# Graph network layers: where the folded products' weights, relu tiles and row sums are placed

## The diff under test

- Convolution 1's raw next weights (`Wc2`) are loaded into free columns of `H` after the last sparse product, and the fold reads them there; convolution 2's (`W_out`) and its bias and norm constants are loaded at that convolution's start.
- Relu tiles come back in pairs of two node tiles, in four slots of a pair each; for convolution 1 two of the slots lie in `H` and are loaded before the last quarter's store. Each relu quarter is stored in two halves. Only pairs from the ninth on wait for the last quarter's store.
- The row sums of the last quarters leave their places: three go between the last quarter's scalings and its statistics (convolution 1), four go into the later node stage (convolution 2 and the tail tile).

```diff
--- before.py
+++ after.py
@@ -260,6 +260,18 @@
         half16, row_c, row_f = (cols[:, k:k + 1] for k in (28, 29, 30))
         row_i = cols[:, 27:28].bitcast(I32)
         row_src = sq[:, 0:1].bitcast(I32)
+        w2_pre = Hf[:, 512:512 + M2 * C3]
+        NPR, P9 = (NT + 1) // 2, QCOL[3] // (2 * P)
+
+        def pair_slot(i, p, rows, m):
+            k, w_ = p % 4, 2 * m * P
+            if i == 1 and k < 2:
+                flat = Hf[0:rows, 1088 + w_ * k:1088 + w_ * (k + 1)]
+            else:
+                k -= 2 if i == 1 else 0
+                flat = Sflat[0:rows, w_ * k:w_ * (k + 1)]
+            return flat.rearrange("p (m n) -> p m n", m=m)
+
         merge_new, merge16 = wreg[:, 704:784], wreg[:, 1152:1232]
 
         names = """l_apart l_last_oh merge_ready third_done third_evac gate_zero in_gate in_small in_edges in_types in_x in_cw tables_tt tables_T t_onehot t_mm t_evac tn_stored
@@ -394,18 +406,22 @@
                 sp.dma_start(dinv_q[:, 0:QW[q]], DI_d[None, QCOL[q]:QCOL[q] + QW[q]].broadcast_to([P, QW[q]])).then_inc(s["dinv_in"], 16)
 
             def store_relu(i, q, dram, rows, m):
-                k0 = FE0[i] + 2 * m * (q + 1)
-                sp.wait_ge(s["fe_evac"], k0)
-                sp.dma_start(dram[:, :, QCOL[q]:QCOL[q] + QW[q]], rst[0:rows, 0:m, 0:QW[q]]).then_inc(s["r_stored"], 16)
-
-            def ring_tiles(i, dram, rows, m):
-                for t in range(NT):
-                    k = NT * (i - 1) + t
-                    if t >= 4:
-                        sp.wait_ge(s["cv_done"], NT * (i - 1) + t - 3)
-                    wd = min(P, NC - P * t)
-                    slot = Sflat[0:rows, (t % 4) * 512:(t % 4) * 512 + m * P].rearrange("p (m n) -> p m n", m=m)
-                    sp.dma_start(slot[:, :, 0:wd], dram[:, :, P * t:P * t + wd]).then_inc(s[f"ring{t % 4}"], 16)
+                hw = QW[q] // 2
+                for c in range(2):
+                    sp.wait_ge(s["fe_evac"], FE0[i] + (2 * q + c + 1) * m)
+                    sp.dma_start(dram[:, :, QCOL[q] + c * hw:QCOL[q] + (c + 1) * hw], rst[0:rows, 0:m, c * hw:(c + 1) * hw]).then_inc(s["r_stored"], 16)
+
+            def load_pair(i, p, dram, rows, m):
+                a_, b_ = 2 * P * p, min(NC, 2 * P * p + 2 * P)
+                sp.dma_start(pair_slot(i, p, rows, m)[:, :, 0:b_ - a_], dram[:, :, a_:b_]).then_inc(s[f"ring{p % 4}"], 16)
+
+            def load_pairs(i, p0, dram, rows, m):
+                for p in range(p0, NPR):
+                    if p == P9:
+                        sp.wait_ge(s["r_stored"], 128 * i)
+                    if p >= 4:
+                        sp.wait_ge(s["cv_done"], NT * (i - 1) + 2 * (p - 4) + 2)
+                    load_pair(i, p, dram, rows, m)
 
 
             sp.wait_ge(s["merge_ready"], 1)
@@ -421,25 +437,33 @@
                 dinv_quarter(1, q)
                 if q:
                     store_relu(1, q - 1, R2_d, R2, M2)
+            sp.wait_ge(s["spmm_done"], UNIT0[2])
+            sp.wait_ge(s["third_done"], 2)
+            sp.dma_start(w2_pre[0:R2, :].rearrange("p (m f) -> p m f", m=M2), d["Wc2"].rearrange("(m p) f -> p m f", m=M2)).then_inc(s["w2_in"], 16)
+            sp.wait_ge(s["r_stored"], 96)
+            load_pair(1, 0, R2_d, R2, M2)
+            load_pair(1, 1, R2_d, R2, M2)
             store_relu(1, 3, R2_d, R2, M2)
             quarter_used(sp, 1, 3)
-            sp.dma_start(w[0:R2, 0:M2 * C3].rearrange("p (m f) -> p m f", m=M2), d["Wc2"].rearrange("(m p) f -> p m f", m=M2)).then_inc(s["w2_in"], 16)
-            sp.wait_ge(s["r_stored"], 64)
+            load_pair(1, 2, R2_d, R2, M2)
+            load_pair(1, 3, R2_d, R2, M2)
             sp.dma_start(merge16, CM_d).then_inc(s["w1_in"], 16)
-            ring_tiles(1, R2_d, R2, M2)
+            load_pairs(1, 4, R2_d, R2, M2)
             for q in range(4):
                 dinv_quarter(2, q)
+                if q == 0:
+                    sp.wait_ge(s["cv_evac"], NT)
+                    sp.dma_start(w[0:R3, 0:M3 * C].rearrange("p (m f) -> p m f", m=M3), d["W_out"].rearrange("(m p) f -> p m f", m=M3)).then_inc(s["w3_in"], 16)
+                    for k, nm in enumerate(("b_out", "g_out", "be_out")):
+                        sp.dma_start(w[:, C3 + C * k:C3 + C * k + C], pb(nm)).then_inc(s["w3_in"], 16)
                 if q:
                     store_relu(2, q - 1, R3_d, R3, M3)
             store_relu(2, 3, R3_d, R3, M3)
             quarter_used(sp, 2, 3)
+            sp.wait_ge(s["r_stored"], 128 + 96)
+            load_pairs(2, 0, R3_d, R3, M3)
             sp.wait_ge(s["const_kept"], 16)
             sp.dma_start(ident16, ID_d).then_inc(s["ident_in"], 16)
-            sp.dma_start(w[0:R3, 0:M3 * C].rearrange("p (m f) -> p m f", m=M3), d["W_out"].rearrange("(m p) f -> p m f", m=M3)).then_inc(s["w3_in"], 16)
-            for k, nm in enumerate(("b_out", "g_out", "be_out")):
-                sp.dma_start(w[:, C3 + C * k:C3 + C * k + C], pb(nm)).then_inc(s["w3_in"], 16)
-            sp.wait_ge(s["r_stored"], 128)
-            ring_tiles(2, R3_d, R3, M3)
 
             sp.wait_ge(s["bn_aff"], 2)
             for k, nm in enumerate(("W_self1", "W_neigh1", "sb1", "W_self2", "W_neigh2", "sb2")):
@@ -887,15 +911,20 @@
 
                         v.tensor_tensor(S[:, gi, 0:QW[q]].rearrange("p (c w) -> p c w", c=2), ps[:, bank:bank + 2, 0:hw],
                                         dinv_q[:, 0:QW[q]].rearrange("p (c w) -> p c w", c=2), ALU.mult).then_inc(s["spmm_evac"], 1)
-                        out_degree(12 * (i - 1) + 3 * q + gi)
+                        if q < 3:
+                            out_degree(12 * (i - 1) + 3 * q + gi)
                     dve.wait_ge(s["third_done"], 2 * (i - 1) + q // 2 + 1)
                     for c in range(2):
                         r0, at = third_rows(q, c)
                         ins = v.tensor_tensor(S[r0:r0 + 32, 2, at:at + hw], ps[r0:r0 + 32, 7, 0:hw], dinv_q[r0:r0 + 32, c * hw:c * hw + hw], ALU.mult)
                     ins.then_inc(s["third_evac"], 1)
-                    out_degree(12 * (i - 1) + 3 * q + 2)
+                    if q < 3:
+                        out_degree(12 * (i - 1) + 3 * q + 2)
                     if q:
                         stats_of(i, q - 1, rows, m)
+                if i == 1:
+                    for t in (9, 10, 11):
+                        out_degree(t)
                 stats_of(i, 3, rows, m)
 
             def stats_of(i, q, rows, m):
@@ -927,10 +956,11 @@
                 dve.wait_ge(s["fold_mm"], i)
                 v.tensor_copy(wreg[:, m * F:(m + 1) * F], ps[:, 4, 0:F])
                 for mi in range(m):
-                    ins = v.tensor_scalar(wreg[0:rows, mi * F:(mi + 1) * F], wreg[0:rows, mi * F:(mi + 1) * F], sq[0:rows, mi:mi + 1], None, ALU.mult)
+                    raw_w = (w2_pre if i == 1 else wreg)[0:rows, mi * F:(mi + 1) * F]
+                    ins = v.tensor_scalar(wreg[0:rows, mi * F:(mi + 1) * F], raw_w, sq[0:rows, mi:mi + 1], None, ALU.mult)
                 ins.then_inc(s["fold_w"], 1)
                 dve.wait_ge(s["fold_w"], i)
-                dve.wait_ge(s["r_stored"], 64 * i)
+                dve.wait_ge(s["r_stored"], 128 * i)
                 dst = bigC3 if F == C3 else hA
                 for t in range(NT):
                     dve.wait_ge(s["cv_done"], NT * (i - 1) + t + 1)
@@ -947,7 +977,6 @@
             v.tensor_copy(wreg[:, 720 + 2 * C3 + P:720 + 3 * C3], merge16[:, 64:80]).then_inc(s["w1_ready"], 1)
             step(v.memset(Sflat[:, :], 0.0))
             feature_conv(2, R3, M3)
-            out_degree(NT - 1)
             fold(2, R3, M3, C, col("g2", R3), col("be2", R3), "w3_in")
             split(hA, H1, dinv)
             step(v.memset(wreg[:, 288:416], 1.0))
@@ -956,6 +985,9 @@
             def node_quarters(i, fn, width=C):
                 for q in range(4):
                     k = 4 * NODE_ORDER[i] + q
+                    if i == 3 and q < 2:
+                        out_degree(21 + 2 * q)
+                        out_degree(22 + 2 * q)
                     dve.wait_ge(s["nq_done"], k + 1)
                     n, t0 = QT[q], 6 * q
                     fn(ps[:, 4 + q % 2, 0:n * width].rearrange("p (t f) -> p t f", f=width), t0, n)
@@ -1271,7 +1303,7 @@
                 for q in range(4):
                     hw = QW[q] // 2
                     if q or i > 1:
-                        act.wait_ge(s["r_stored"], 16 * (4 * (i - 1) + q))
+                        act.wait_ge(s["r_stored"], 32 * (4 * (i - 1) + q))
                         act.wait_ge(s["bn_read"], FE0[i] + 2 * m * q)
                     for c in range(2):
                         for mi in range(m):
@@ -1581,17 +1613,17 @@
                 pe.wait_ge(*((s["w2_in"], 16) if i == 1 else (s["w3_in"], 64)))
                 pe.wait_ge(s["fe_evac"], FE0[i] + 8 * m)
                 for mi in range(m):
```

(8 more changed lines are left out.)

## What the kernel has to compute

```python
def gcn_conv(x, W, b, src, dst, n):
    h = x @ W
    ...
    deg = jax.ops.segment_sum(jnp.ones_like(d, dtype=h.dtype), d, num_segments=n)
    dinv = jnp.where(deg > 0, jax.lax.rsqrt(deg), 0.0)
    norm = dinv[s] * dinv[d]
    out = jax.ops.segment_sum(h[s] * norm[:, None], d, num_segments=n)
    return out + b

def batchnorm(x, g, b):
    mean = jnp.mean(x, axis=0)
    var = jnp.mean(jnp.square(x - mean), axis=0)
    return g * (x - mean) * jax.lax.rsqrt(var + EPS) + b
...
h = relu(batchnorm(gcn_conv(x, W_in, b_in, src, dst, n), g_in, be_in))
te1 = relu(t @ Wt1 + bt1)
h = batchnorm(relu(gcn_conv(h, Wc1, bc1, src, dst, n) + te1), g1, be1)
te2 = relu(t @ Wt2 + bt2)
h = batchnorm(relu(gcn_conv(h, Wc2, bc2, src, dst, n) + te2), g2, be2)
return relu(batchnorm(gcn_conv(h, W_out, b_out, src, dst, n), g_out, be_out))
```

## Where the time went without the edit

| What | Before |
|---|---|
| time, median of 3 | 1745.39 us |
| the profiled execution: its time / its span | 1752.3 us / 1750.5 us |
| busy share PE / DVE / ACT / POOL | 83% / 63% / 33% / 54% |
| mean DMA rate over the span | 54 GB/s |
| chain that ended last, by engine | PE 46%, POOL 21%, DVE 13%, issue 10%, DMA 4% |
| mean granted TensorE clock | 0.914 |

### Its profile

One profiled execution on the slowest core, in us unless ns is written; L12 is line 12 of the kernel. 1 busy time (PEld: TensorE's weight loads), 2 busy tenths in 40 slices (PEclk: granted clock), 3 DMA queues, 4 the chain that ended last, 5 costly groups with the idle time before them and its releaser, 6 DMA issues.

```text
span 1750.5 us, 30063 instructions
## 1 busy us (share of the span) xinstructions
PE 1456.3 (83%) x8781; PEld 924.3 (53%) x8781; DVE 1108.5 (63%) x3298; ACT 574.6 (33%) x956; POOL 937.1 (54%) x1273
## 2 busy tenths in 40 slices
PE   5999999977899679969778979946988888888874
PEld 3555555456445275547656767633554444444443
DVE  5999999843534525652332372446988888787876
ACT  1444444321211101101001063214655555555551
POOL 0322222477777777767770000047777777777770
PEclk9999999978899889967669788977999999999997
DMA  4211111210111250111000000036333333333340
GB/s 107 63 59 58 58 58 58 63 12 2 35 42 42 71 135 21 31 46 23 2 3 2 1 1 22 1 75 84 94 90 88 87 89 87 88 86 89 86 102 14
DMA packets 127184, 95.12 MB, mean 54 GB/s; under 512 B 54454, under 2 KB 112851, under 8 KB 126995
## 3 DMA queue, kind: packets, MB, share of 16 engines
q1 hardware_dynamic: 97858, 69.58, 14.2%
q0 software_dynamic: 27648, 24.55, 7.4%
q10 hardware_dynamic: 1608, 0.06, 0.1%
HBM read 72.98 MB, written 21.13 MB: 54 GB/s over the span
## 4 chain that ended last, share of the span: by engine, by line
PE 46%; POOL 21%; DVE 13%; issue 10%; DMA 4%; ACT 3%; POOLq 2%; DVEq 0%; ACTq 0%; SPq 0%
POOL adj L578 20%; PE ps L1501 18%; PE ps L1553 6%; DVE H L677 5%; PE ps L1396 3%; PE ps L1699 2%; PE ps L1595 2%; PE ps L1679 2%; PE ps L1527 2%; PE ps L1402 2%; PE ps L1609 2%; PE ps L1425 2%; POOLq L522 2%; DVE H L678 1%; ACT adj L1312 1%
## 5 line engine op out<-in xcount | busy, mean ns | idle before, releaser
L1699 PE MATMUL ps<-adj 128*128 128x392 f16 x2496 | 438.1, 333 | 82.5 <-DVE adj L1101 82.5
L555 POOL DMA_INDIRECT zst<-in_node_type,zix x416 | 415.2, 998 | 156.8 <-issue 131.1
L578 POOL DMA_INDIRECT adj<-hv_nodes,H x416 | 407.1, 979 | 131.7 <-issue 125.6
L1699 PEld LDWEIGHTS ps<-adj 128*128 128x128 f16 x2496 | 238.0, 99 | 254.2 <-DVE adj L1101 83.8
L1501 PE MATMUL ps<-adj,H 128*96 128x384 f16 (+3 forms) x1800 | 323.7, 343 | 48.7 <-ACT H L1249 48.7
L1501 PEld LDWEIGHTS ps<-adj,H 128*96 128x96 f16 (+1 forms) x1800 | 207.8, 117 | 158.8 <-issue 59.3
L677 DVE TENSOR_SCALAR H<-dinv_q,big 128x400 f16<-128x400 f16 x784 | 199.6, 314 | 28.2 <-PE ps L1396 27.8
L1396 PE MATMUL ps<-H 128*128 128x400 f16 x784 | 163.0, 340 | 21.5 <-DVE H L678 20.4
L524 POOL COPY big<-big 128x12 f32 x196 | 31.2, 197 | 224.5 <-DVE H L678 179.7
L1396 PEld LDWEIGHTS ps<-H 128*128 128x128 f16 x784 | 81.3, 117 | 106.3 <-issue 60.6
L1192 ACT ACTIVATE adj<-ps 128x400 f32 (+1 forms) x196 | 98.7, 504 | 114.0 <-PE ps L1396 110.3
(11 more groups left out here) (305 smaller groups left out, 1964.2 us busy)
## 6 DMA issues: line engine op xcount, KB each, us to landing
adj<-type_src_rows SPq DMA_DIRECT2D x104, 119.0 KB
adj<-gate_edges SPq DMA_DIRECT2D x104, 96.0 KB
S<-in_edge_attr SPq DMA_DIRECT2D x104, 80.0 KB
zst<-in_node_type,zix POOLq DMA_INDIRECT x416
adj<-hv_nodes,H POOLq DMA_INDIRECT x416
S<-relu SPq DMA_DIRECT2D x24, 216.0 KB
gate_edges<-big SPq DMA_DIRECT2D x26, 192.0 KB
gate_edges<-S SPq DMA_DIRECT2D x26, 192.0 KB, 2.0
```

What stands on the lines that cost most here:

```text
L555: g.indirect_dma_start(out=zst[:, j % 2, k:k + 1], out_offset=None, in_=d["node_type"][:, None], in_offset=bass.IndirectOffsetOnAxis(ap=zi ...
L578: g.indirect_dma_start(out=lh[:, b % LB, k, :], out_offset=None, in_=HV_d, in_offset=bass.IndirectOffsetOnAxis(ap=ldst[:, c:c + 1], axis=0 ...
L1699: ins = mm(ps[:, 2 * g_ + c, 0:SH], mst[:, par, k, 2 * FW * g_:2 * FW * (g_ + 1), :].rearrange("p m a -> p (m a)"), ohn[:, par, k, c * SH: ...
```

## Measured

Run time went down by 1.4%.

| | Before | After |
|---|---|---|
| median time | 1744.64 us (4 runs, 1742.39 to 1746.34) | 1719.61 us (4 runs, 1716.94 to 1721.44) |
| ratio to before, 95% interval | | 0.9857 (0.9842 to 0.9873) |
| the profiled execution's own time / span | 1752.3 / 1750.5 us | 1719.73 / 1718.0 us |
| mean granted TensorE clock | 0.914 | 0.922 |

The ratio is 24.9 us less (0.0143 of 1744.64; 22.2 to 27.6 us). The two profiled spans differ by 32.5 us. Of that, 5.5 us lie ahead of the change: the last sparse product of convolution 1 began at 566.86 us before and at 561.34 after, and the same 5.5 us were there already at 466.18 and 460.66 us, ahead of all changed code. Each execution wanders by some microseconds, so the trace is read here by pieces and the ratio decides on the whole.

What follows compares the result with a forecast made beforehand. The prediction took the serial chain through VectorE, DMA and TensorE in both convolutions' tails to bound the kernel. Savings of 12.7 us (convolution 1) and 14.5 us (convolution 2) sum to 27.2 us, giving 1718 us, between 1708 and 1728.

Steps and rivals of the forecast that it cites:

- What the tails save reaches the end whole: Both convolution tails: later work and the final GpSimd gathers wait on the next sparse product, so savings reach the end.
- The way to the other side: Convolution 2's products: TensorE at the 1.2 GHz level for 32 of 85 us, ending at 1750 us; chance of slower 0.03.
- A row sum of 3.4 us ahead of the third-group scalings idles TensorE: Last quarter of each convolution: TensorE idles 5.70 us behind the row sum; moving it gives back 3.4 us in each.
- Loading the weights early: Wait ahead of the fold's product: 4.1 us less in convolution 1; weights and constants 1.1 us earlier in convolution 2.
- the row sum ahead of convolution 2's fold: Convolution 2's tail: another row sum of 3.40 us stands ahead of the fold; moving it saves 3.3 us.
- The product loop of convolution 1: Convolution 1's tail: pairs hold twice the relu tiles ahead, so the loop falls from 36.7 to 31.5 us, 5.2 us less.
- A shorter idle gives the last blocks of convolution 2 back 3.7 us of clock: Convolution 2's last feature blocks: from 10.7 us at a clock near 0.60 to about 7 us, after a shorter idle.
- The product loop of convolution 2: Convolution 2's tail: 23 us at clock 0.50; longer prefetch alone gives some 1.5 us, 3 us counted in all.
- a chance of the high clock: Convolution 2's product loop: leaving the 1.2 GHz level would give up to 9 us; only part was counted, within 3 us.

## Afterwards

### Why the prediction was right, and where its terms were off

The prediction was 1718 us (1708 to 1728), faster by 27.2 us; measured were 1719.61 us, 24.9 us less. The main cause is that the tails of the two feature convolutions (last feature blocks, fold, product loop: a serial chain ahead of the next sparse product) lost waits at three places: ahead of the last feature blocks, ahead of the fold's product, and inside the product loop. Of these the loop of convolution 1 is the largest, 36.73 us before and 28.12 after. With the row sums moved alone the kernel took 10.0 us less (7.0 to 12.9), with the pairs of relu tiles alone 8.4 (5.2 to 11.4); with both, and the weights still late, 19.2 (15.9 to 22.7); and the early weights add the remaining 5.7 by the medians, 5.05 by the traces.

Piece by piece, from the chains of the two profiled executions:

| Piece of the chain | Before, us | After, us | Gained | Forecast |
|---|---|---|---|---|
| conv. 1: idle ahead of the last feature blocks | 5.68 | 2.38 | 3.3 | 3.4 |
| conv. 1: last block to the fold's product | 9.63 | 5.69 | 3.9 | 4.1 |
| conv. 1: product loop | 36.73 | 28.12 | 8.6 | 5.2 |
| conv. 2: sparse products and the blocks among them | 94.05 | 95.12 | -1.1 | 0 |
| conv. 2: idle ahead of the last feature blocks | 5.68 | 2.38 | 3.3 | 3.4 |
| conv. 2: last feature blocks | 10.70 | 7.90 | 2.8 | 3.7 |
| conv. 2: last block to the fold's product | 8.51 | 4.27 | 4.2 | 4.4 |
| conv. 2: product loop | 23.22 | 21.59 | 1.6 | 3.0 |
| sum | | | 26.6 | 27.2 |

These are single executions, and the one before was a long one (1752.3 us, against a median of 1744.64), so some gains in the table are too large. The loop of convolution 1, for one, took 36.7, 35.5 and 35.0 us in the three profiled kernels that had the old ring. That the sum came as close as it did is in part luck: convolution 1's loop gave 3.4 us more than forecast, while convolution 2's loop gave 1.4, its last blocks 0.9 and its sparse products 1.1 us less.

- **What the tails save reaches the end whole.** Right. The store of node rows that the GpSimd gathers wait for moved from 1165.52 to 1132.95 us, 32.6 us, and the span by 32.5 us (5.5 us of both arose ahead of the change). Nothing behind the tails gave the gain back. The way to the other side, TensorE at the 1.2 GHz level for 32 us of convolution 2's products, did not come: the granted clock there was 0.86 over the first 18.9 us and 1.00 over the next 76.1, against 0.91 and 1.00 before.
- **A row sum of 3.4 us ahead of the third-group scalings idles TensorE.** Right in place and size: 3.3 us in each convolution, and with the row sums alone the same 2.4 us of idle were left.
- **Loading the weights early is worth 4.1 us in convolution 1 and 1.1 us in convolution 2, the row sum ahead of convolution 2's fold 3.3 us.** Right for the whole change (3.9 and 4.2 us of a forecast 4.1 and 4.4), but such a wait has no fixed split into parts. With the early weights alone the kernel took 1.9 us less, in an interval that holds zero (-0.5 to 4.2), because the next wait lay just behind: the first relu tile came at 614.54 us, 3.1 us after the folded weights were ready (611.47). With the whole change but late weights it took 1726.08 us, so behind the other parts the early weights are worth 5.7 us; the intervals are too wide to set 5.7 against 1.9, but the traces have 5.05 us against 2.2 (1.1 in each convolution). In convolution 1 only 2.1 us of the 3.9 were the early weights' own then: with pairs and half stores, the late weights already came sooner, and 9.63 us had become 7.79. In convolution 2 the row sum ahead of the fold and the late constants hid each other: from the last block to the fold's product it took 8.51 us before, 8.49 with the sum moved alone, 7.42 with the early loads alone, 7.22 with all but the early loads, and 4.27 with all.
- **The product loop of convolution 1 goes from 36.7 to 31.5 us.** The mechanism was right, the term was mis-sized: it went to 28.1. I took the chain's piece for one tile, 1.26 us, as TensorE's pace (25 tiles make 31.5). Such a piece holds the whole of a tile's product, while tiles follow one another closer: unbroken after the change, four tiles begin at 609.01 and the next four at 612.93, 0.98 us a tile. The old loop was set by a trip around its ring, as its chain (start, us, what) shows:

```profile
627.68 1.26 PE ps L1595 x8
...
628.96 3.90 DMA S<-relu
...
632.90 1.26 PE ps L1595 x8
```

  A tile's product of 1.26 us and the load into the slot that it freed (3.8 to 5.5 us) make 5.2 us for four tiles here, 1.3 us a tile. After the change a trip is 2.24 and 6.2 us, 8.5 us for eight tiles (617.61 to 626.09), 1.06 us a tile, near TensorE's pace. Some 1.7 of the 8.6 us are not the ring's: the first four tiles took 7.3 us before, at a granted clock of 0.56, and 5.7 us after, at 0.70, a gain that the forecast did not count. That depth took the waits out is read from these trips and by exclusion: with the pairs loaded as two transfers of one tile the loop took 27.1 us, and with the first two pairs not issued early 28.1 us, so neither the size of a transfer nor the early issue counts. No run varied the depth by itself.
- **A shorter idle gives the last blocks of convolution 2 back 3.7 us of clock.** Not shown. The same blocks took 10.70 us at a granted clock of 0.57 before, but 8.14 us at 0.76 with the early weights alone and 7.83 us at 0.80 with the pairs alone, both with the old idle of 5.7 us. In the five profiled kernels with the short idle they took 7.90, 7.90, 7.93, 6.24 and 6.23 us. The means, 8.89 and 7.24 us, are 1.7 us apart, but the two groups overlap and each time is from one execution; the rest of the 2.8 us in the table is where the clock happened to fall. The forecast's measure, 5.6 us in other quarters, was also too short: those blocks are 384 columns wide and these 416, which makes an estimated 6.1 us. The loss of 1.1 us in convolution 2's sparse products is scatter as well: their first stretch took 17.92 us before and 19.00 after, but between 17.99 and 19.35 in the other kernels, without order.
- **The product loop of convolution 2 gives 3 us, half of it from a chance of the high clock.** That half did not come. The loop took 21.6 us in all five kernels with the deep prefetch; after the change TensorE was busy throughout (21.57 of 21.60 us) and the granted clock was 0.50, the 1.2 GHz level. Only the load waits of 1.6 us were to be had. The Trainium skill ("TensorE: Matmul & The Clock Gate", Part 1) tells of a throttled default that activity releases; this stretch shows an engine that the profile calls busy for 21 us and that is not released.

What stays open: the pairs and the early weights without the moved row sums were not run together; the half stores and the relaxed wait of the pairs (only from the ninth on for the last quarter's store) were in every run with pairs and not tested apart; and why convolution 2's loop keeps the low clock was not tested.

### What to carry to other kernels

Parts of a change to one serial chain are not worth fixed sums: where two waits end close together, taking one away alone gives little (2.2 us in the traces for the early weights), and the same step behind the others gives its full wait (5.05 us). So ask of each wait not only how long it is, but what would end last in its place. Size a ring by the trip around it (product plus reload, over its depth) against the pace of unbroken tiles, not by the length of one tile's piece in the chain.

### What the runs showed of the hardware

The last feature blocks of convolution 2, the same 16 matmuls each time, took between 6.2 and 10.7 us as the granted clock over them lay between 1.00 and 0.57. Four stretches show it, from the kernel before, the one with the early weights alone, the one with the pairs alone, and the one with one-tile transfers (columns: window, us, busy and count of PE, PEld, DVE, ACT and POOL, granted clock, DMA share, GB/s):

```profile
756.70:767.30 10.60, 10.60 (x16) 2.99 (x16) 6.88 (x8) 1.81 (x3) 8.16 (x9) 0.57 0.02 0
```

```profile
754.90:763.10 8.20, 8.12 (x16) 2.46 (x16) 6.89 (x8) 1.71 (x4) 6.37 (x7) 0.76 0.02 0
```

```profile
745.70:753.50 7.80, 7.77 (x16) 2.38 (x16) 6.76 (x8) 1.63 (x3) 5.04 (x6) 0.80 0.05 3
```

```profile
735.30:741.50 6.20, 6.20 (x16) 1.91 (x16) 3.61 (x7) 1.81 (x3) 4.98 (x6) 1.00 0.13 32
```

Ahead of the second and the third TensorE had idled 5.7 us, with a granted clock of 0.74 and 0.68 over that idle; ahead of the fourth 2.4 us, at 1.00. A short idle did not settle it: after the change it was 2.4 us as well, and the blocks ran at 0.79. A gain of 2 or 3 us in one such stretch of two single executions is not to be put down to the change. A loop of small float32 products (72 rows, 48 columns) kept TensorE busy for 21.6 us at the 1.2 GHz level, though the sparse products right behind it ran at 0.96 over their first 42 us.
